# Second walk of a GNN layer: loads of rows issued by ScalarE, stores alone by SyncE, and a product of three views split into three instructions

### What is the reference?

```python
h = jax.nn.relu(x @ W_ft + b_ft)
pos = h[:, :3]
dpos = pos[src] - pos[dst]
dist = jnp.linalg.norm(dpos, axis=1, keepdims=True)
dist_norm = dist / jnp.max(dist)
direction = dpos / (dist + 1e-08)
dir_sum = jnp.sum(direction, axis=1, keepdims=True)
transformed = h[src] @ W_conv + b_conv
for i in range(NUM_OBS):                      # 4 views
    v_rel = velocity_factor * jnp.minimum(dist_norm, v_obs[i])
    gamma = 1.0 / jnp.sqrt(1.0 - v_rel * v_rel)
    aberr = 1.0 / (gamma * (1.0 + v_rel * dir_sum))
    msgs = transformed * aberr
    agg = jax.ops.segment_sum(msgs, dst, num_segments=n_nodes)
    ...
```

### What does the change do?

SyncE issues only the stores, without the lag of four groups in its program. ScalarE issues the load of rows, six groups ahead of its own work, after it has staged the late indices. Of the four views VectorE now takes 0, 1 and 3, each in an instruction of 128x280, and ScalarE takes view 2.

```diff
--- before.py
+++ after.py
@@ -297,7 +297,7 @@
                                             held[:, :, at:NU * TPU], 0.0))
 
         ZEROS = 5000
-        VECTOR_VIEWS, SCALAR_VIEWS = (0, 1, 2), (3,)
+        VECTOR_VIEWS, SCALAR_VIEWS = (0, 1, 3), (2,)
 
         def is_sorted():
             return nc.values_load(sorted_flag[0:1, 0:1], min_val=0, max_val=1) == 1
@@ -1676,7 +1676,6 @@
             with ExitStack() as ctx:
                 ALL = RING
                 AHEAD = 2
-                STORE_LAG = 4
                 put = [tensor(ctx, f"w_put{b}", [P, TPU, WIN]) for b in range(4)]
                 weighed = [tensor(ctx, f"w_weighed{b}", [P, TPU, VIEWS, WIN]) for b in range(4)]
                 total = [tensor(ctx, f"w_total{h}", [P, VIEWS, 2 * SPAN]) for h in range(TOTALS)]
@@ -1711,18 +1710,11 @@
                         sp.dma_start(aggT[:, :, bass.ds(base, SPAN)], total[h][:, :, 0:SPAN])\
                             .then_inc(stored, 16)
 
-                    def load(i, spans):
+                    def put_out(i, spans):
                         for s in range(spans):
-                            g = ALL * i + s
-                            if not (isinstance(i, int) and i == 0):
-                                sp.wait_ge(unit_summed, 2 * (g - ALL + 1))
-                                load_early_rows(sp, g, s)
-                            if not (isinstance(g, int) and g < STORE_LAG):
-                                store(g - STORE_LAG, (s - STORE_LAG) % TOTALS)
-
-                    rounds(sp, RR, load, RLAST, ALL)
-                    for g in range(NG - STORE_LAG, NG):
-                        store(g, g % TOTALS)
+                            store(ALL * i + s, s % TOTALS)
+
+                    rounds(sp, RR, put_out, RLAST, ALL)
                     sp.wait_ge(stored, 16 * NG)
 
                 @block.vector
@@ -1756,13 +1748,11 @@
                                 scales[s % TOTALS][:, VIEWS, here].unsqueeze(2).to_broadcast([P, TPU, WIN]),
                                 ALU.is_equal).then_inc(put_ready, 1)
                             dve.wait_ge(put_ready, u + 1)
-                            views = slice(0, len(VECTOR_VIEWS))
-                            room = [P, TPU, len(VECTOR_VIEWS), WIN]
-                            last = nc.vector.tensor_tensor(
-                                weighed[b % 4][:, :, views, :],
-                                put[b % 4][:, :, :].unsqueeze(2).to_broadcast(room),
-                                scales[s % TOTALS][:, views, here].rearrange("p v k -> p k v").unsqueeze(3)
-                                .to_broadcast(room), ALU.mult)
+                            for v in VECTOR_VIEWS:
+                                last = nc.vector.tensor_tensor(
+                                    weighed[b % 4][:, :, v, :], put[b % 4][:, :, :],
+                                    scales[s % TOTALS][:, v, here].unsqueeze(2).to_broadcast([P, TPU, WIN]),
+                                    ALU.mult)
                             last.then_inc(by_vector, 1)
 
                             if not (isinstance(g, int) and g == 0):
@@ -1780,6 +1770,12 @@
                         act.wait_ge(late_in[s], 16 * LATES[s % 2] * i)
                         copy_late_indices(g, s)
 
+                    def load_rows(g, s):
+                        if isinstance(g, int) and not ALL <= g < NG:
+                            return
+                        after(act, unit_summed, 2 * (g - ALL + 1))
+                        load_early_rows(act, g, s)
+
                     def hold_scales(g, s):
 
                         after(act, by_vector, 2 * (g - TOTALS + 1))
@@ -1791,6 +1787,7 @@
                         for g, s, u, b in units(i, spans):
                             if b % 2 == 0:
                                 stage_late(g + LATE_AHEAD, i + (s + LATE_AHEAD) // ALL, (s + LATE_AHEAD) % ALL)
+                                load_rows(g + LATE_AHEAD, (s + LATE_AHEAD) % ALL)
                             if b % 2 == 0 and not (isinstance(g, int) and g + AHEAD >= NG):
                                 hold_scales(g + AHEAD, (s + AHEAD) % TOTALS)
                             act.wait_ge(put_ready, u + 1)
```

### What did one profiled run look like?

One profiled execution on the slowest core, in us unless ns is written; L12 is line 12 of the kernel. 1 busy time (PEld: TensorE's weight loads), 2 busy tenths in 40 slices (PEclk: granted clock), 3 DMA queues, 4 the chain that ended last, 5 costly groups with the idle time before them and its releaser, 6 DMA issues. The chain is left out here.

```text
span 4052.2 us, 112775 instructions
## 1 busy us (share of the span) xinstructions
PE 3308.9 (82%) x30227; PEld 3058.4 (75%) x30227; DVE 3124.5 (77%) x9490; ACT 2832.1 (70%) x6989; POOL 2715.2 (67%) x2871
## 2 busy tenths in 40 slices
PE   7777777777888880888888808984999999999998
PEld 5666666666777670888888807874999999999998
DVE  4888888888888888877777776874777777777776
ACT  4777778777778771777777604445777787878776
POOL 1677777777777773677777500776777777777775
PEclk9889999999888885999999959997999999999999
DMA  6444444444444442687878785874333333333332
GB/s 165 135 117 117 120 120 118 118 121 122 119 118 124 119 121 59 156 203 199 201 199 203 184 260 170 249 234 113 76 75 74 74 74 74 74 74 74 74 74 55
DMA packets 607943, 522.77 MB, mean 129 GB/s; under 512 B 336465, under 2 KB 501665, under 8 KB 607833
## 3 DMA queue, kind: packets, MB, share of 16 engines
q1 hardware_dynamic: 471000, 296.84, 26.6%
q0 software_dynamic: 91248, 188.95, 20.3%
q10 hardware_dynamic: 45585, 35.71, 2.8%
HBM read 343.60 MB, written 177.59 MB: 129 GB/s over the span
## 5 line engine op out<-in xcount | busy, mean ns | idle before, releaser
L998 POOL DMA_INDIRECT w_src_row<-node_table,w_at_src x1021 | 967.7, 948 | 329.8 <-issue 293.7
L2704 POOL DMA_INDIRECT edge_room<-h_table,g_at_dst x980 | 938.0, 957 | 319.1 <-issue 268.5
L1832 PE MATMUL w_pw<-w_weighed,w_row_in 128*128 128x224 f32 x3140 | 625.7, 356 | 129.5 <-ACT w_weighed L1799 127.5
L1832 PEld LDWEIGHTS w_pw<-w_weighed,w_row_in 128*128 128x128 f32 x3140 | 585.4, 190 | 169.8 <-issue 163.9
L1528 POOL DMA_INDIRECT w_row_in<-node_table,w_at_late x549 | 526.7, 959 | 248.6 <-issue 148.6
L2843 PE MATMUL g_ps<-edge_room,g_same 128*128 128x129 f32 x3920 | 481.4, 278 | 0.0
L2843 PEld LDWEIGHTS g_ps<-edge_room,g_same 128*128 128x128 f32 x3920 | 454.2, 192 | 0.0
L2939 DVE TENSOR_TENSOR g_pick<-g_sp,node_f 128x1024 bf16<-128x1024 f32 x196 | 239.4, 1222 | 261.8 <-PE g_sp L2807 242.6
L2927 DVE TENSOR_SCALAR g_same<-iota_f,g_lo,g_record 128x256 f32<-128x256 f32 x1176 | 408.5, 414 | 8.9 <-DVE g_lo L2917 8.8
L2855 PE MATMUL g_ps<-edge_room,g_win_same 128*128 128x129 f32 x3136 | 392.8, 278 | 1.8 <-ACT edge_room L2756 1.8
L1170 PE MATMUL w_rec<-w_vals,w_hot_wide 128*128 128x112 f32 x3140 | 386.8, 278 | 0.0
(11 more groups left out here) (325 smaller groups left out, 6367.2 us busy)
## 6 DMA issues: line engine op xcount, KB each, us to landing
gathered<-w_src_row SPq DMA_DIRECT2D x79, 462.0 KB
w_row_in<-gathered SPq DMA_DIRECT2D x79, 462.0 KB
aggT<-w_total SPq DMA_DIRECT2D x157, 224.0 KB
gathered<-w_src_row SPq DMA_DIRECT2D x78, 396.0 KB
w_row_in<-gathered SPq DMA_DIRECT2D x78, 396.0 KB
aggT<-w_zeros ACTq DMA_DIRECT2D x157, 159.5 KB
a_in<-aggT SPq DMA_DIRECT2D x50, 500.0 KB
a_again<-aggT SPq DMA_DIRECT2D x24, 1024.0 KB
```

The costliest lines, as they stand in the source:

```text
L998: pool.indirect_dma_start(src_row[q.h][:, k, :], None, node_table, bass.IndirectOffsetOnAxis(ap=at_src[q.h][:, k:k + 1], axis=0),).then_in ...
L1832: last = nc.tensor.matmul(pw[b % 4][:, :, :], row_in[s][:, b % 2 * TPU + k, 0:F], weighed[b % 4][:, k, :, :], start=(k == 0), stop=(k == T ...
L2704: pool.indirect_dma_start(h_row[r][:, j, 0:F], None, h1_table, bass.IndirectOffsetOnAxis(ap=at_dst[r][:, j:j + 1], axis=0),).then_inc(rows ...
```

### How fast was the old version?

| what | value |
|---|---|
| time, median of 3 runs | 4045.23 us (4040.9 to 4054.46) |
| profiled execution, its own time / span in the trace | 4053.78 us / 4052.2 us |
| second walk in the trace | about 1628 to 2329 us, 157 groups |
| busy in the stretch 2000 to 2100 us | PE 89.9, DVE 79.8, ACT 73.2, POOL 74.8 us |
| DMA engines in that stretch | busy share 0.80, 203 GB/s; granted TensorE clock 1.00 |
| store of w_total, load of rows | 224 KB; 396 or 462 KB, in turn |

### Did it help?

Change in run time: +1.1%.

The changed kernel takes 4090.65 us (median of 4 runs, 4086.65 to 4093.8) beside 4043.39 us for the kernel before (now the median of 4 runs) on the same chip: a ratio of 1.0111, 95% interval 1.0089 to 1.0133. It is slower, by about 45 us at that ratio. The profiled execution has a span of 4086.9 us against 4052.2 us.

What follows compares the result with a forecast made beforehand. The prediction took a chain of stores, each issued when the one before has landed, to bound the second walk. It added 145 x 0.2 = 29 us to 4045 us, giving 4074 us, range 3985 to 4135 us.

Steps and rivals of the forecast that it cites:

- The pace is the chain of stores, before and after: Second walk: each store is issued only when the previous one has landed; ScalarE waits 1.26 us a group, 4.50 us a group.
- The load takes DMA time from the store under way, 0.2 us a group: Second walk: the load in its own queue delays the store's landing 0.2 us net, 29 us over 145 groups.
- The load starts 0.5 to 1 us behind the store, as before: Second walk: the moved load still starts 0.5 to 1 us after the store, but no longer lets it go first.
- No gain from the load's tail: Second walk: taking the load out of the store's queue gains nothing from the load's tail.
- The other way that the prediction named: Second walk: load's tail held the next store; stores alone every 4.08 us save 61 us (3984 us); chance of faster 0.27.
- VectorE's split product costs little at the end: Second walk, VectorE: three products of about 438 ns replace one of 1028 ns, at most 0.57 us a group, mostly hidden.
- ScalarE's wait can hold the issue: Second walk, ScalarE: issuing the load costs some 0.4 us a group, which its 1.26 us of waiting can hold.

### Why was the prediction right, and where a term was off?

**Main cause.** The second walk is paced by a chain of stores, each issued when the one before it has landed. Moving the load of rows to ScalarE gave it a DMA queue of its own and brought it from 0.84 to 0.25 us behind the store (medians). Since then 110 of the load's 128 packets (145 ns each) run among the store's packets (25 ns each) on average, against 13 before. From issue to landing a store takes 4.57 us instead of 4.30, and the walk, 157 groups, 741.2 us instead of 700.7. With this move alone, and VectorE's product left whole, the kernel was slower by a ratio of 1.0105; with the load's transfer cut to one partition and all its issues and waits kept, it was faster than before, by a ratio of 0.9861 (4006.34 against 4062.59 us).

**The pace is the chain of stores, before and after: right.** ScalarE waits for a store's landing in 104 of 106 groups after the change as well, and the next store is issued 0.22 us behind the last update of its semaphore, the counter that tells of the landing, against 0.21 us before.

**The load takes DMA time from the store under way, 0.2 us a group: right in kind, too small in size.** It is 0.23 us a group by the matmuls (4.74 against 4.51 us in 500 us) and 0.28 us by the stores (4.78 against 4.51). The sum took 145 groups of 0.2 us, 29 us (the trace has 149 loads in the walk); the walk grew by 40.5 us, 0.26 us for each of its 157 groups. The forecast of 4074 us lies 17 us under the measured 4090.65, within its range. The term was an estimate without a row, and that it came so near is in part luck: at about the two ends of the distance that it assumed, the runs lost 43 us (load 0.49 us behind the store, 4077.92 against 4034.92 us) and 19 us (1.04 us behind it, 4050.89 against 4031.72 us).

**The load starts 0.5 to 1 us behind the store, as before: wrong.** It now starts 0.25 us behind it (median), at 2004.12 against 2003.87 us in the timeline. The prediction took the old distance over, though in ScalarE's program the issue stands straight behind the copy that the same landing releases. Placed at 0.49 us the loss was a ratio of 1.0103, at 1.04 us 1.0046, at 1.16 us 1.0038. So the distance carries about three fifths of the loss (1.0111 to 1.0046). The two later places also start ScalarE's products 0.37 us sooner, but that is no part of the gain: the next store follows its predecessor's landing by 0.21 us there as well. The rest stays although the load then follows later than before; the queue of its own, where 23 to 26 load packets still come among the store's on average, accounts for it best. With the load at 1.04 us that mean comes from few rounds: of 114 rounds, 20 begin while five or more packets of the previous load are still to come, and take 5.38 us; the others take 4.37 us. A run with the two queues at just 0.84 us was not made, so the exact shares stay open.

**No gain from the load's tail: right.** The other way that the prediction named was that the end of the load had held up the next store, so that stores alone in their queue would come every 4.08 us (3984 us in all). Then a store's first packet should come sooner with the load gone from its queue. From issue to first packet it took 1.37 us before and 1.44 us after. Even with the load cut to one partition a group took 4.26 us.

**VectorE's split product costs little at the end: right.** Three products of 440 ns replace one of 1028 ns; with this part alone the ratio was 1.0005 (0.9996 to 1.0015), no loss that the noise lets one see, and the idle time ahead of VectorE's additions fell from 95.3 to 79.1 us in 500 us.

**ScalarE's wait can hold the issue: right.** An issue takes 0.35 us, and ScalarE's first product starts 1.17 us behind its copy instead of 0.80 us. ScalarE waits 1.1 us a group for the store all the same (118.4 us in 106 groups), and the next store still follows its predecessor's landing at once. With the same issues and waits and the load's transfer cut to one partition, the kernel was faster than before, not slower.

The Trainium skill, in "DMA: Bandwidth & Descriptors", section "Queues, rings and completion order", says that each DMA engine takes turns between the queues that have work for it. The traces agree: 110 load packets among the store's with two queues and the load 0.25 us behind, 26 with two queues and 1.04 us, 13 with one queue and 0.84 us. The same page, under "Issuing engines are not separate DMA queues", says that issuing from several engines saves only the time of issue, as all transfers run on the same 16 DMA engines. This kernel is a case of it, with a loss on top: the time saved on SyncE was time in which it waited.

### What carries over to other kernels?

Where a chain of dependent transfers sets the pace, ask of every other transfer when its packets run beside the chain's: here a large one put in a second queue just behind a small one slowed it, and the same one behind it in one queue had let it go first. Moving an issue to an idle engine is no gain if the engine that it leaves was waiting. Look at what releases the issue at its new place, and for an issue that must sit in another queue, try it later: 0.8 us later cost one moved line here and gave back three fifths of the loss. But a load that starts later also ends later, and can meet the next store of the chain.

### What was not expected of the hardware?

- The end of a store hides most of its delay. In the kernel before, 1.73 us pass between its last packet and its landing; after, 0.71 us. The transfer grew by 1.22 us, and the round by only 0.28 us. The length of a transfer is a poor measure of what a mixing costs; the time from issue to landing is the one to take.
- The DMA engines' busy share fell while the kernel became slower: 0.80 before and 0.70 after in 2000 to 2100 us. Over 1750 to 2250 us a load packet took 217 ns on average before and 173 ns after (the median is 145 in both). A lower share was no sign of room won.
- ScalarE's sequencer runs ahead of its engine. With the load's issue placed behind ScalarE's two copies of scales, it came at 2000.65 us, ahead of the second copy at 2000.73, and the load moved by only 0.24 us, from 0.25 to 0.49 us behind the store.
